# Values of the attention turned once per iteration and placed by a DMA, projections in three groups, expert matrices split 10 and 14

### What is the reference?

```python
def cell(h, x):                                   # 256 steps, one after the other
    gi = x @ W_ih + b_ih
    gh = h @ W_hh + b_hh
    r = sigmoid(i_r + h_r); z = sigmoid(i_z + h_z)
    n = tanh(i_n + r * h_n)
    return (1.0 - z) * n + z * h
...
q, k, v = hs @ Wq, hs @ Wk, hs @ Wv               # (4, 256, 256) each; 16 heads, q and k in pairs of 8
q, k = apply_rope(q), apply_rope(k)
attn = causal(q1, k1, v) - lam * causal(q2, k2, v)
x = x + (rms_norm(attn) * (1.0 - LAMBDA_INIT)).reshape(b, s, D) @ Wo
...
for e in range(8):                                # 24 matrices wg, wu, wd are quantised to -1, 0, 1
    y = bitlinear(square(relu(bitlinear(xf, wg[e]))) * bitlinear(xf, wu[e]), wd[e])
    out = out + where(idx == e, y, 0.0)
```

### Which lines change?

Before, the values lay with keys along the free dimension (`vT`, written by GpSimd), and TensorE turned the last 128 keys' values again for every unit, next to the turned probabilities in bank A; ScalarE copied both. Now the 8 new value rows of an iteration are turned once, at step 3, copied by ScalarE to 32 partitions of `vst`, and placed by one DMA in `vk` with keys on partitions. The product of unit 0 with the values moves from step 7 to step 0 of the next iteration, next to that of unit 1, and both are read by VectorE together in step 1. The projections are done two at a time in steps 0, 1 and 2. Ten expert matrices go with the iterations of 128 keys, fourteen with the later ones. In steps 3 to 7 of the iterations with 128 keys, the first eight matmuls of bank R write 64 columns instead of 32. The diff, cut to its core:

```diff
-        vT = view(ar_v, 0, [KC, B, T])
-        v0 = sb("v0", [P, B, KC, P])
+        vk = view(ar_v, 0, [2, B, KC, P])
+        vst = sb("vst", [P, KC * P])
...
-            for i, w in enumerate((wg, wu, wd)):
-                with sp.Fori(1 if i == 0 else 0, E) as e:
-                    sp.wait_ge(w_mul, e * U + i * U * E)
-                    sp.dma_start(dst, whole(w[bass.ds(e, 1)])).then_inc(wld, 16)
+            def next_weights(m):
+
+                sp.wait_ge(w_mul, m * U)
+                sp.dma_start(dst, whole((wg, wu, wd)[m // E][m % E:m % E + 1])).then_inc(wld, 16)
+
+            def place_values(i):
+
+                sp.wait_ge(v_cp, i * U)
+                if i > 1:
+                    sp.wait_ge(o_mm, (i - 1) * U)
+                at = (i - 1) * U
+                sp.dma_start(vk[at % P:at % P + U, at // P].rearrange("t b h f -> t (b h f)"),
+                             vst[3 * COLS:P, :]).then_inc(v_in, 16)
+
+            for i in range(1, NBLK + 1):
+                if 2 <= i <= EARLY + 1:
+                    next_weights(i - 1)
+                if HALF + 1 <= i <= NBLK - 3:
+                    next_weights(i + SHIFT + 1)
+                place_values(i)
...
-            with eng.Fori(3, HALF + 1) as i:
+            with eng.Fori(3, EARLY + 2) as i:
                 iteration(i, True, P, P, -2, -3)
-            iteration(HALF + 1, True, T, P, None, -3)
-            iteration(HALF + 2, True, T, T, -3, None)
-            with eng.Fori(HALF + 3, 3 * E + 3) as i:
-                iteration(i, True, T, T, -3, -4)
-            iteration(3 * E + 3, True, T, T, None, -4)
-            with eng.Fori(3 * E + 4, NBLK) as i:
-                iteration(i, True, T, T, None, None)
+            iteration(EARLY + 2, True, P, P, None, -3)
+            with eng.Fori(EARLY + 3, HALF + 1) as i:
+                iteration(i, True, P, P, None, None)
+            iteration(HALF + 1, True, T, P, SHIFT, None)
+            with eng.Fori(HALF + 2, NBLK - 1) as i:
+                iteration(i, True, T, T, SHIFT, SHIFT - 1)
+            iteration(NBLK - 1, True, T, T, None, SHIFT - 1)
...
-            def values(i, v):
-                past(pool, at_mm, v(-8))
-                for s in range(KC):
-                    g.tensor_copy(vT[:, s, :, bass.ds(i * U - U, U)], tb(qkv[:, 4 + s, :])).then_inc(v_rdy, 4)
...
-                p, w = n % 2, 64 * (L // P) + P
+                p, w = n % 2, 64 * (L // P)
...
-                    if L == T and Lp == P and 3 <= s < 3 + B:
-                        act.wait_ge(v0_mm, s - 2)
-                        a.copy(v0[:, s - 3], bP[:, 0:D].rearrange("p (h d) -> p h d", h=KC)).then_inc(v0_cp, 1)
+                    if s == 3 and L:
+                        act.wait_ge(v_tr, v(0))
+                        if not (isinstance(i, int) and i == 1):
+                            act.wait_ge(v_in, i * 16 - 16)
+                        a.copy(vst[3 * COLS:P, :], bP[3 * COLS:P, 256:512]).then_inc(v_cp, U)
...
+                x = KC if n == 1 else 1
                 dve.wait_ge(o_mm, v(s - L_P - 7))
-                TT(om[:, n % 2], bO[:, 0:64].rearrange("p (h q) -> p h q", h=8),
-                   C["hmask"].unsqueeze(2).broadcast_to([P, 8, U]), ALU.mult).then_inc(o_rd, 1)
+                TT(om[:, n % 2, 0:x].rearrange("p x h q -> p (x h) q"),
+                   bO[:, 0:x * 64].rearrange("p (h q) -> p h q", q=U),
+                   C["hmask"][:, 0:x * 8].unsqueeze(2).broadcast_to([P, x * 8, U]), ALU.mult).then_inc(o_rd, x)
 
             def own_sums(v, s, n, L):
                 b, h = at_unit(n)
                 dve.wait_ge(o_rd, v(s - L_P - 7))
-                if n == 0:
+                if n == 1:
                     past(dve, aa_rdy, v(-16))
-                nc.vector.tensor_reduce(AT[:, h].rearrange("p (q b) -> p q b", b=B)[:, :, b],
-                                        om[:, n % 2].rearrange("p h q -> p q h"), AX_X, ALU.add).then_inc(att_done, 1)
+                for x in range(0 if n == 1 else h, h + 1):
+                    nc.vector.tensor_reduce(AT[:, x].rearrange("p (q b) -> p q b", b=B)[:, :, b],
+                                            om[:, n % 2, x if n == 1 else 0].rearrange("p h q -> p q h"), AX_X,
+                                            ALU.add).then_inc(att_done, 1)
...
+                    if own and own[0] == 0:
+                        own = None
...
-                                    last = mm(copies(bR, wide // B)[:, :, o:o + B], w(0, m, k, wp),
-                                              h[:, k, :, part].unsqueeze(1).broadcast_to([P, wide // B, B]), start=False,
+                                    n = (2 if part == 2 and u > 2 else 1) * wide // B
+                                    last = mm(copies(bR, n)[:, :, o:o + B], w(0, m, k, wp),
+                                              h[:, k, :, part].unsqueeze(1).broadcast_to([P, n, B]), start=False,
...
+                    past(pe, v_cp, v(-8))
                     pe.wait_ge(hist_rdy, v(1))
                     past(pe, proj_rd, v(-8))
+                if ms[0] == 4:
+                    pe.wait_ge(qk_rd, v(0))
...
+                if ms[-1] == 3:
+                    last.then_inc(proj_mm, U)
                 if ms[-1] == 5:
-                    last.then_inc(proj_mm, U)
+                    last.then_inc(pv_mm, U)
...
-                if n == 0:
-                    pe.wait_ge(v_rdy, v(0))
                 for c in range(L // P):
-                    mm(bA[:, c * 64:(c + 1) * 64], pr[:, n % 2, c * P:(c + 1) * P], Cm[:, n % 2], start=True,
-                       stop=True)
-                o = 64 * (L // P)
-                nc.tensor.transpose(bA[:, o:o + P], vT[:, h, b, L - P:L], ident).then_inc(at_mm, 1)
+                    last = mm(bA[:, c * 64:(c + 1) * 64], pr[:, n % 2, c * P:(c + 1) * P], Cm[:, n % 2], start=True,
+                              stop=True)
+                last.then_inc(at_mm, 1)
...
-                w = 64 * (L // P)
+                to = bO[:, 64:128] if n == 1 else bO[:, 0:64]
                 pe.wait_ge(at_cp, v(s - L_O - 7))
-                past(pe, o_rd, v(s - L_O - 8))
-                if L > P:
-                    mm(bO[:, 0:64], v0[:, b, h, :], As[:, n % 2, 0:64], start=True, stop=False)
-                mm(bO[:, 0:64], As[:, n % 2, w:w + P], As[:, n % 2, w - 64:w], start=(L == P),
-                   stop=True).then_inc(o_mm, 1)
-
-            def first_values(b):
-
-                if b >= 1:
-                    pe.wait_ge(v0_cp, b)
+                if n > 1:
+                    pe.wait_ge(o_rd, v(s - L_O - 8))
+                for c in range(L // P):
+                    last = mm(to, vk[:, c, b, h, :], As[:, n % 2, c * 64:(c + 1) * 64], start=(c == 0),
+                              stop=(c == L // P - 1))
+                last.then_inc(o_mm, 1)
+
+            def first_mixes(i, v, L):
+
+                pe.wait_ge(v_in, i * 16 - 16)
+                past(pe, o_rd, v(-16))
+                mix(v, -1, 0, L)
+                mix(v, 0, 1, L)
+
+            def turn_values(v):
+
+                pe.wait_ge(proj_rd, v(0))
                 for h in range(KC):
-                    last = nc.tensor.transpose(bP[:, h * P:(h + 1) * P], vT[:, h, b, 0:P], ident)
-                last.then_inc(v0_mm, 1)
+                    last = nc.tensor.transpose(bP[:, 256 + h * P:256 + (h + 1) * P],
+                                               qkv[:, 1 + h:5 + h, :].rearrange("p m c -> p (m c)"), ident)
+                last.then_inc(v_tr, U)
...
-                    if s == 0 and L:
-                        project(v, range(3))
-                    if s == 1 and L:
-                        project(v, range(3, 6))
-                    if L == T and Lp == P:
-                        if s == 3:
-                            pe.wait_ge(proj_rd, v(0))
-                        if 3 <= s < 3 + B:
-                            first_values(s - 3)
-                        if s == L_O:
-                            pe.wait_ge(v0_cp, B)
+                    if s < 3 and L:
+                        project(v, range(2 * s, 2 * s + 2))
+                    if s == 3 and L:
+                        turn_values(v)
                     for lag, stage in ((L_S, score), (L_T, turn), (L_O, mix)):
                         un = unit(s, lag, L, Lp)
-                        if un:
+                        if un and stage is mix and un[0] == 0:
+                            continue
+                        if un and stage is mix and un[0] == 1:
+                            first_mixes(i, v, Lp)
+                        elif un:
```

More of the change, by code:

```diff
@@ L35 @@
 for _name, _n in (("ident", P), ("cos", T), ("sin", T), ("qmask", SM),
-                  ("sel", 64), ("even", 1), ("odd", 1), ("hmask", 8), ("blk16", P), ("causal", T), ("tri", 2 * U),
+                  ("sel", 64), ("even", 1), ("odd", 1), ("hmask", 16), ("blk16", P), ("causal", T), ("tri", 2 * U),
                   ("selb", B), ("rev", E)):
@@ L62, in constants @@
```

(30 more changed lines are left out.)

### Where does the old version spend its time?

One profiled execution on the slowest core, in us unless ns is written; L12 is line 12 of the kernel. 1 busy time (PEld: TensorE's weight loads), 2 busy tenths in 40 slices (PEclk: granted clock), 3 DMA queues, 4 the chain that ended last, 5 costly groups with the idle time before them and its releaser, 6 DMA issues.

```text
span 822.2 us, 38321 instructions
## 1 busy us (share of the span) xinstructions
PE 735.4 (89%) x12974; PEld 649.6 (79%) x12974; DVE 679.0 (83%) x3700; ACT 496.0 (60%) x1912; POOL 275.3 (33%) x659
## 2 busy tenths in 40 slices
PE   4357999999999999999999999999999997828985
PEld 2134899999999999999999999999989985615443
DVE  3855788888888888889899999999989977557695
ACT  2455377777777777776777777777655555125311
POOL 3330333434333343343333333333333330022430
PEclk9786599999999999999999999999999998655899
DMA  7100000000000000000000000000000000000000
GB/s 260 29 1 2 3 17 15 13 13 13 24 15 13 13 13 13 13 24 5 16 15 13 13 13 13 13 13 2 3 2 0 0 1 1 1 0 1 1 20 32
DMA packets 13201, 13.74 MB, mean 17 GB/s; under 512 B 2300, under 2 KB 12376, under 8 KB 13144
## 3 DMA queue, kind: packets, MB, share of 16 engines
q1 hardware_dynamic: 13144, 13.01, 5.0%
HBM read 11.96 MB, written 1.05 MB: 16 GB/s over the span
## 4 chain that ended last, share of the span: by engine, by line
PE 72%; DVE 15%; ACT 6%; issue 4%; DMA 1%; SPq 1%; POOL 0%; DVEq 0%; ACTq 0%; POOLq 0%
PE bank_A L1362 9%; PE bank_M L1349 6%; PE bank_R L1311 6%; PE bank_S L1349 6%; PE bank_Z L1293 5%; PE bank_O L1374 5%; PE bank_N L1321 5%; PE bank_P L1335 4%; PE bank_A L1365 3%; PE bank_R L1293 3%; PE bank_R L1260 2%; PE bank_O L1373 2%; DVE ar_x L1044 2%; ACT ar_gates L585 2%; ACT ar_gates L581 1%
## 5 line engine op out<-in xcount | busy, mean ns | idle before, releaser
L509 POOL TENSOR_TENSOR qb<-qT,cf 128x128 f32<-128x128 f32 x256 | 121.0, 474 | 169.9 <-DVE hp L916 165.2
L1362 PE MATMUL bank_A<-Cm,pr 128*128 128x64 f32 x768 | 128.1, 276 | 0.3 <-ACT As L625 0.3
L625 ACT COPY As<-bank_A 128x192 f32<-128x192 f32 (+1 forms) x256 | 88.3, 345 | 55.5 <-PE bank_A L1365 51.2
L1362 PEld LDWEIGHTS bank_A<-Cm,pr 128*128 128x128 f32 x768 | 106.1, 192 | 17.5 <-DVE Cm L962 0.8
L1293 PE MATMUL bank_Z<-hp,whp 128*128 128x32 f16 x2048 | 93.1, 184 | 0.0
L1374 PE MATMUL bank_O<-As 128*128 128x64 f32 x512 | 92.3, 262 | 0.0
L1321 PE MATMUL bank_N<-hp,whp 128*128 128x16 f16 x2048 | 89.4, 173 | 0.0
L1311 PE MATMUL bank_R<-hp,whp 128*128 128x32 f16 x2192 | 81.4, 182 | 1.7 <-DVE hp L885 1.6
L609 ACT ACTIVATE tz<-zsum 128x8 f32<-128x8 f32 x256 | 54.3, 212 | 41.9 <-DVE zsum L885 41.9
L1374 PEld LDWEIGHTS bank_O<-As 128*128 128x128 f32 x512 | 78.4, 193 | 0.3 <-issue 0.2
L611 ACT ACTIVATE d1h<-nsum 128x8 f32<-128x8 f32 x256 | 55.7, 218 | 31.9 <-DVE nsum L885 29.2
(11 more groups left out here) (348 smaller groups left out, 2167.6 us busy)
## 6 DMA issues: line engine op xcount, KB each, us to landing
ar_att<-in_L_ffn_wg SPq DMA_DIRECT2D x8, 256.0 KB, 2.7
ar_att<-in_L_ffn_wu SPq DMA_DIRECT2D x8, 256.0 KB, 2.6
ar_att<-in_L_ffn_wd SPq DMA_DIRECT2D x8, 256.0 KB, 2.7
xtb<-in_x SPq DMA_DIRECT2D x4, 256.0 KB, 5.3
out<-ar_v SPq DMA_DIRECT2D x32, 32.0 KB, 1.8
ar_whh<-in_L_cond_W_hh SPq DMA_DIRECT2D x1, 768.0 KB, 4.8
ar_wih<-in_L_cond_W_ih SPq DMA_DIRECT2D x1, 768.0 KB, 7.0
cf<-in_consts SPq DMA_DIRECT2D x1, 571.0 KB, 5.5
```

Source lines behind the costliest of these rows:

```text
L509: g.tensor_tensor(qb[:, n % 4], qT[:, h, :, b].unsqueeze(1).broadcast_to([P, SM, U]), C["qmask"].unsqueeze(2).broadcast_to([P, SM, U]), AL ...
L625: a.copy(As[:, p, 0:w], bA[:, 0:w]).then_inc(at_cp, 1)
L1362: mm(bA[:, c * 64:(c + 1) * 64], pr[:, n % 2, c * P:(c + 1) * P], Cm[:, n % 2], start=True, stop=True)
```

### How long did it take before?

| | |
|---|---|
| median of 3 runs | 819.9 us (817.32 to 823.26) |
| profiled execution, its own time | 824.03 us |
| its span | 822.2 us |
| mean granted TensorE clock | 0.929 of full speed |
| TensorE busy | 735.4 us (89%) |
| VectorE busy | 679.0 us (83%) |
| ScalarE busy | 496.0 us (60%) |
| GpSimd busy | 275.3 us (33%) |

### What did the forecast say?

VectorE's loop to the new state bounds plain steps, TensorE only steps with projections. Iterations fall from 19.2 to 19.0 us, about 6 us over 31 iterations: 814 us, between 803 and 825.

### What happened to the run time?

The kernel now needs 1.4% more time.

| | before | changed |
|---|---|---|
| median of 4 runs | 821.51 us (817.32 to 823.26) | 833.6 us (831.51 to 836.02) |
| ratio | | 1.0135, 95% interval 1.010 to 1.017 |
| profiled execution, its own time, and span | 824.03, 822.2 us | 831.51, 829.6 us |
| mean granted TensorE clock | 0.929 | 0.939 |
| first to last new state of the recurrence | 616.7 us | 628.9 us |

The kernel became slower by about 12 us. (A fourth run of the kernel before moves its median from 819.9 to 821.51 us.) The last line of the table is worked out from the starts of `hp<-h,hp` on VectorE; it rises by 12.2 us, as much as the medians differ, while what lies ahead of and behind it is 4.8 us shorter in this one profile.

What follows compares the result with a forecast made beforehand.

Steps and rivals of the forecast that it cites:

- the loop is tight on both sides: Recurrence, 256 keys: new state there at 566.27, TensorE loading next weights at 566.34; VectorE's loop 2.23 us, next sum right behind.
- nearly all of the work removed from a plain step turns into waiting: Plain steps of the recurrence: VectorE's loop stays at about 2.2 us, so removing the transpose gains only 0.02 us.
- the transpose holds TensorE 0.12 us: TensorE, every unit: transpose row 280 ns but 0.12 us held; 256 removed free about 31 us, step 3 returns some 7.
- 2.74 at step 0 (two projections and the extra product of 0.2 us): Step 0 after the change, TensorE-bound: 2.74 us, against about 2.86 for each of two projection steps before.
- four of 2.22: The last four steps of an iteration after the change: 2.22 us each, against 2.25 for plain steps before.
- the forecast of an iteration's change (0.2 us shorter): Iteration with 256 keys: eight steps sum to 19.2 us before and 19.0 after, 0.2 us shorter.
- Step 2 was forecast at 2.54: Step 2 after the change, carrying the third group of projections on TensorE: 2.54 us.
- The price of a group: Projections on TensorE: 18 matmuls in each of two steps cost 0.6 us at 0.033 each; 12 in each of three, 0.4.
- the strongest way to a slower kernel: VectorE's doubled product and two more sums in step 1, step 0 waiting for DMA: 0.5 us an iteration more, 835 us.
- the wider columns of bank R: Bank R's wider columns on TensorE: fit into the same wait for the new state, no cost given.
- an iteration with 128 keys gains the same 0.2 us as one with 256: Iterations with 128 keys: same 0.2 us gain taken as an estimate, giving about 6 us over 31 iterations.

### Why was the prediction wrong?

The main cause of the slowdown is the move of unit 0's product with the values from step 7 to step 0 of the next iteration, with VectorE reading units 0 and 1 together in step 1. That move alone, made in the kernel before, cost 12.7 us (835.3 against 822.65); taken back in the changed kernel it gave 18 us (815.47 against 833.6, with constant values in the products). The move gives the values' DMA time to land; the changed kernel's trace shows no wait of TensorE for that DMA beyond a single one of 0.4 us.

How the move costs: TensorE works through its matmuls in order, and with 256 keys it was hardly idle in the kernel before (179.4 of 180 us busy). A product taken out of step 7 leaves a hole there, because step 0 cannot start before the new state, and this did not come sooner for it: in step 7 it came 2.35 us after the one before, where it had been 2.21. The same work then stands in step 0, where the projections already make TensorE the later of the two. Steps 7 and 0 together took 5.41 us instead of 5.01, and 4.84 with unit 0 back. TensorE waited 0.59 us ahead of step 0 for the state; with unit 0 back it was 0.03, and with the move alone, in the kernel before, 0.33. A second wait of 0.17 us, ahead of step 2, comes from VectorE, whose two sums now stand ahead of the state in step 1; it went when one of them was moved behind the state. The changed kernel has both waits and the kernel before with the move only the first, which fits the 18 us against 12.7. The Trainium skill, page "TensorE: Matmul & The Clock Gate", section "Part 2: What happens when you issue a matmul", says that matmuls stay in program order and only weight loads are pulled ahead; the trace agrees, the weight loads of bank R too wait 4.8 us in nine iterations for the state, with nothing behind them brought forward.

Point by point:

- That the loop is tight on both sides, the new state there 0.07 us ahead of TensorE: right. That nearly all of the work removed from a plain step turns into waiting, with 0.02 us left as a gain: only in part. Steps 5 and 6 went from 2.25 and 2.24 to 2.17 and 2.21 us, so step 5 kept its whole gain, without a wait, and the waits ahead of steps 6 and 7 were 0.02 and 0.10 us.
- That the transpose holds TensorE 0.12 us: right as a row, wrong as what its removal saves. Its neighbours were cheaper for it. In the chain of the kernel before, a pair of the product's matmuls right behind the transpose took 0.17 us:

```profile
563.21 0.45 PE bank_A L1362 x4
563.65 0.12 PE bank_A L1365
563.77 0.17 PE bank_O L1373 x2
563.94 0.22 PE bank_O L1374 x2
```

  Without it the four take 0.45 us together instead of 0.39. Summed by starts over an iteration, the transposes took 0.92 us, and the products rose from 3.15 to 3.57: half of the saving is given back, and the single turn in step 3 costs 0.22.
- The failed step is the sum's "2.74 at step 0 (two projections and the extra product of 0.2 us)" beside "four of 2.22" for steps 4 to 7. The extra product is four matmuls with 256 keys, 0.45 us, not the two of the row that was read. And the wait that the product leaves behind at the end of step 7 was no term of the sum: it measured 0.59 us ahead of step 0. Steps 0 and 7 were forecast to fall together from 5.11 to 4.96 us, and went from 5.01 to 5.41. That is 0.55 of the 0.8 us by which the forecast of an iteration's change (0.2 us shorter) missed what was measured (0.64 us longer).
- Step 2 was forecast at 2.54 and took 3.26: the forecast took a plain 2.25 us for it before, but it also carries the total and a turn of the expert matrix and had taken 2.75. Its rise of 0.51 us instead of 0.29 is the second miss; 0.17 of it is the wait for VectorE. The third group of projections is not the main cause, as putting the projections back into two groups moved the time by only 2 us. The price of a group was close: 18 projection matmuls took 0.52 us, where 0.6 was forecast from a row of three.
- VectorE's doubled product and second sum were named as the strongest way to a slower kernel, 0.5 us an iteration and 835 us together with the DMA. The time came out there, but that is luck: they are the smaller part. With the second sum moved behind the state the kernel took 830.5 us, about 3 us less, and the DMA cost nothing visible.
- That the wider columns of bank R (64 instead of 32, with 128 keys) fit into the wait: right in the time, since narrow ones gave 832.98 us. In the trace they lengthen the R gate by 0.1 us in steps 3 and 4 and a little less in 5 and 6, and an iteration by 0.19 us, under 2 us in all.
- That an iteration with 128 keys gains the same 0.2 us as one with 256, marked as an estimate: wrong. Those with an expert matrix became longer, 18.5 us for 18.0, and with the move, the projections and the columns all undone they still took 18.05.

The rest of the change gives about what was forecast, 6 us, but not in the way that was forecast, so this agreement is partly luck. With unit 0 back the changed kernel is 7.5 us faster than the kernel before (815.47 against 823.0). By its trace the 15 iterations with 256 keys are 4.3 us shorter together, nine with 128 keys and a matrix 2.2 us longer, and five with 128 keys, which lost their matrix by the new split, 3.3 us shorter (17.3 us each for 18.0). In the kernel before, the late iterations without a matrix were no shorter than those with one (19.7 to 20.2 us against 19.7). So the split of 10 and 14 matrices, to which the forecast gave nothing, may be worth some 3 us, an estimate from these traces. It stays open, as the split was not tried alone; with the products' place, the projections and the columns all undone it stayed in a kernel of 818.08 us, so it is no main cause of the slowdown. A race-free kernel that keeps real values by DMA and has unit 0 in step 7 was not tried either; the values' rows may only be written when the last unit has been multiplied, in step 6.

### What carries over to other kernels?

In a loop where an engine's work and a dependency chain are equally long, the place of work counts as much as its amount: take it out of a step and the hole stays, put it into a full step and it is paid in full. So write the sum per step, with every piece that each step carries, before moving anything between steps. And when a pipeline stage is delayed to give a DMA time, price the delay of the stage, not only the landing.

### What did the runs show of the hardware?

A float32 transpose of 128 by 128 has a row of 280 ns, holds TensorE 0.12 us, and taking it away saved only about 0.06, since the two float32 matmuls right behind it took 0.17 us instead of 0.22. The Trainium skill, "TensorE: Matmul & The Clock Gate", section "Part 4: PE-mode transpose", has about 275 ns for a transpose inside a kernel (in bf16); the row agrees in size, but neither number is what the queue gains.

Doubling 32 columns to 64 in eight 16-bit matmuls of the R gate lengthened them by 0.1 us in all, 0.012 us each, from 0.025 to 0.038, at the full granted clock. The projections' matmuls, also 64 columns of 16-bit data, took 0.029 us each, so the number of columns alone does not set the time. What does was not tested.
